# A new order of TensorE's filler products between the units of two attentions

### What is the reference?

```python
def _L0_xattn_ref(x, context, ln_gamma, ln_beta, Wq, Wkv, Wo, bo, mask):
    ...
    q = xn @ Wq
    kv = context @ Wkv
    k, v = jnp.split(kv, 2, axis=-1)
    ...
    dots = jnp.einsum('bhnd,bhmd->bhnm', q, k) * scale
    dots = jnp.where(mask, dots, -jnp.inf)
    attn = jax.nn.softmax(dots, axis=-1)
    out = jnp.einsum('bhnm,bhmd->bhnd', attn, v)
    ...
    return out @ Wo + bo

def _L1_xattn_ref(x, context, context_mask, Wq, Wk, Wv, Wo):
    ...
    scores = jnp.einsum('bhid,bhjd->bhij', q, k) * scale
    ...
    attn = jax.nn.softmax(scores, axis=-1)
    out = jnp.einsum('bhij,bhjd->bhid', attn, v)
    ...
    return out @ Wo
```

### What was edited?

The three dictionaries of each attention are rewritten, and `STATS` moves from turn 3 to 5 in the first attention and from 5 to 4 in the second. A turn may now lack an entry in `before_t`. No item, buffer, bank or semaphore is added or taken away.

In the first attention the last x tile stays in turn 1 and no longer has q0 behind it; the queries move to turn 2 (q2), turn 5 (q1, q4, q0), turn 6 (q5) and turn 7 (q3, q7, q6), v0 stands ahead of T in turn 2, k1 ahead of T in turn 7, the turned o stands behind PV, and two of the projections (turns 0 and 6) move behind T or PV. In the second attention x0 stands ahead of T in turn 0, x1 and x2 ahead of T in turn 1, v0 and x3 behind PV there, k0 ahead of the projection in turn 4, q3 in turn 6 behind the turned o, and turn 7 has no item.

```diff
             if L == 0:
-                before_t = {0: ["wo"], 1: ["x2"], 2: ["wo"], 3: ["q1"], 4: ["wo"], 5: ["q3"], 6: ["wo"], 7: ["q6"]}
-                after_t = {0: ["o", "x0"], 1: ["o", "x3"], 2: ["o"], 3: ["o", "q2"], 4: ["o"], 5: ["o", "q4"],
-                           6: ["o", "q5"], 7: ["o", "q7"]}
-                after_pv = {0: ["x1"], 1: ["q0"], 2: ["v0"], 4: ["k0"], 6: ["k1"], 7: ["v1"]}
+                before_t = {1: ["x2"], 2: ["wo", "v0"], 4: ["wo"], 5: ["q1", "q4"], 6: ["q5"], 7: ["k1"]}
+                after_t = {0: ["wo", "x0", "x1"], 1: ["x3"], 5: ["q0"], 7: ["q3"]}
+                after_pv = {0: ["o"], 1: ["o"], 2: ["q2", "o"], 3: ["o"], 4: ["o", "k0"], 5: ["o"], 6: ["o", "wo"],
+                            7: ["q7", "q6", "o", "v1"]}
             else:
-                before_t = {0: ["wo"], 1: ["x2"], 2: ["wo"], 3: ["q0"], 4: ["wo"], 5: ["q1"], 6: ["wo"], 7: ["q3"]}
-                after_t = {0: ["o", "x0"], 2: ["o"], 4: ["o"], 5: ["q2"], 6: ["o"]}
-                after_pv = {0: ["x1"], 1: ["x3"], 2: ["v0"], 3: ["k0"]}
-            STATS = 3 if L == 0 else 5
+                before_t = {0: ["wo", "x0"], 1: ["x1", "x2"], 2: ["wo"], 3: ["q0"], 4: ["k0", "wo"], 5: ["q1"],
+                            6: ["wo"]}
+                after_t = {0: ["o"], 2: ["o"], 4: ["o"], 6: ["o", "q3"]}
+                after_pv = {1: ["v0", "x3"], 5: ["q2"]}
+            STATS = 5 if L == 0 else 4
...
-                fillers(before_t[n])
+                fillers(before_t.get(n, []))
```

### Where does the old version spend its time?

How to read it: one execution, slowest core, us unless ns; L and a number is a source line. 1 busy time by engine, 2 the same in 40 slices (tenths; PEclk the granted TensorE clock), 3 DMA queues, 4 the chain that set the end, 5 groups by cost and what they waited for, 6 DMA issues and landing times.

```text
span 2317.6 us, 34536 instructions
## 1 busy us (share of the span) xinstructions
PE 1963.1 (85%) x13752; PEld 1118.5 (48%) x13752; DVE 1601.6 (69%) x2485; ACT 1054.3 (45%) x1463; POOL 546.4 (24%) x524
## 2 busy tenths in 40 slices
PE   2589999999997499999999948999999278999997
PEld 2355566566664344444444425666666133444443
DVE  5476677667675755544445446878888669999997
ACT  2243433443333443322233324555554468778773
POOL 0122222122220000111000011222222015656665
PEclk9989999999997599999999979999999689999998
DMA  7000000000021100000000030000000100000000
GB/s 293 1 1 1 1 2 1 1 2 1 1 74 76 46 1 0 0 0 0 0 0 0 1 120 10 1 2 1 2 1 1 36 1 1 19 19 19 19 37 37
DMA packets 22278, 47.98 MB, mean 21 GB/s; under 512 B 4464, under 2 KB 4592, under 8 KB 20720
## 3 DMA queue, kind: packets, MB, share of 16 engines
q1 hardware_dynamic: 22144, 46.10, 5.4%
HBM read 37.71 MB, written 8.39 MB: 20 GB/s over the span
## 4 chain that ended last, share of the span: by engine, by line
PE 59%; DVE 26%; ACT 5%; issue 5%; POOL 3%; DMA 0%; ACTq 0%; POOLq 0%; SPq 0%; DVEq 0%
PE psum L1169 10%; PE psum L635 10%; PE psum L1155 10%; PE psum L553 9%; PE psum L603 3%; PE psum L592 3%; DVE work_mem L1731 2%; DVE w_mem L1739 2%; PE psum L576 2%; PE psum L616 2%; DVE work_mem L1722 2%; PE psum L1609 2%; PE psum L1597 2%; POOL work_mem L835 2%; PE psum L564 1%
## 5 line engine op out<-in xcount | busy, mean ns | idle before, releaser
L835 POOL TENSOR_TENSOR work_mem<-work_mem 128x616 f32<-128x616 f32 x128 | 155.8, 1217 | 681.7 <-DVE work_mem L736 681.7
L553 PE MATMUL psum<-work_mem,w_mem 128*128 128x512 f16 x1152 | 278.3, 394 | 25.7 <-DVE work_mem L773 25.7
L1597 PE MATMUL psum<-w_mem 128*128 128x512 f16 x1024 | 250.3, 392 | 39.2 <-DVE work_mem L1731 37.7
L635 PE MATMUL psum<-w_mem,work_mem 128*128 128x512 f16 x1152 | 271.1, 392 | 2.8 <-DVE work_mem L791 2.8
L699 ACT ACTIVATE work_mem<-psum 77x1024 f16<-77x1024 f32 x128 | 130.6, 1020 | 274.2 <-PE psum L603 273.8
L1169 PE MATMUL psum<-w_mem,work_mem 128*128 128x512 f16 x1024 | 232.0, 389 | 17.1 <-DVE work_mem L1230 17.1
L1155 PE MATMUL psum<-work_mem,w_mem 128*128 128x512 f16 x1024 | 241.9, 379 | 0.0
L1846 POOL TENSOR_TENSOR work_mem<-work_mem,ctxT 128x512 f32<-128x512 f32 x120 | 182.3, 1550 | 27.9 <-DVE ctxT L1772 15.0
L553 PEld LDWEIGHTS psum<-work_mem,w_mem 128*128 128x128 f16 x1152 | 114.4, 101 | 153.8 <-DVE work_mem L773 27.2
L1597 PEld LDWEIGHTS psum<-w_mem 128*128 128x128 f16 x1024 | 99.3, 100 | 169.1 <-DVE work_mem L1731 52.2
L635 PEld LDWEIGHTS psum<-w_mem,work_mem 128*128 128x128 f16 x1152 | 114.7, 101 | 135.4 <-issue 15.6
(11 more groups left out here) (247 smaller groups left out, 3490.2 us busy)
## 6 DMA issues: line engine op xcount, KB each, us to landing
x_sb<-in_x SPq DMA_DIRECT2D x8, 1024.0 KB, 14.3
out_x<-x_sb SPq DMA_DIRECT2D x8, 1024.0 KB, 4.3
w_mem<-in_w_fc SPq DMA_DIRECT2D x1, 4096.0 KB, 14.8
work_mem<-in_w_proj SPq DMA_DIRECT2D x1, 4096.0 KB, 12.5
work_mem<-in_w2T SPq DMA_DIRECT2D x4, 1024.0 KB, 10.4
work_mem<-in_L_wkv SPq DMA_DIRECT2D x1, 3072.0 KB, 14.1
w_mem<-in_w1T SPq DMA_DIRECT2D x3, 1024.0 KB, 7.0
work_mem<-in_L_wq SPq DMA_DIRECT2D x1, 2048.0 KB, 7.7
```

The source lines that it names most:

```text
L553: last = pe.matmul(psum[:, bank(p), :], wq[:, wi, k, j * P:(j + 1) * P], xT[:, xi, k, :], start=(n == 0), stop=(n == 3 * KC - 1))
L635: last = pe.matmul(psum[:, bank(p), :], oT[:, t % 2, oi, c, :], wo[:, wi, c, :], start=(n == 0), stop=(n == 3 * OC - 1))
L835: pool.tensor_tensor(e[:, g0 % 2], e[:, g0 % 2], mx[:, g0 % 2].unsqueeze(2).to_broadcast([P, 8, NKEY]), ALU.subtract).then_inc(less, 1)
L1597: last = pe.matmul(psum[:, g % FB, :], w["w1"][:, n % KC, m * P:(m + 1) * P], xT[:, b % 2, n // KC, n % KC, :], start=(n == 0), stop=(n == ...
```

### What were the times without the change?

| | |
|---|---|
| median of 3 runs | 2319.92 us (2319.48 to 2320.5) |
| profiled execution, its own time | 2319.44 us |
| its span in the trace | 2317.6 us |
| TensorE busy (matmuls) | 1963.1 us, 85% |
| VectorE busy | 1601.6 us, 69% |
| ScalarE busy | 1054.3 us, 45% |
| GpSimd busy | 546.4 us, 24% |
| first attention, by the windows of the trace | about 80 to 750 us |
| second attention | about 1375 to 1830 us |

### Faster or slower?

Run time went down by 3.5%.

The kernel after takes 2238.52 us (median of 4 runs, 2237.0 to 2241.59) against 2319.75 us before, a ratio of 0.9651 with a 95% interval of 0.9634 to 0.9668: 81 us less. The prediction was 2276 us with a range from 2261 to 2297.

What follows compares the result with a forecast made beforehand. The prediction took TensorE to set the pace, with only its idle time movable: 29 + 11 + 9 = 49 us, less about 5 us for new waits, gives 44 us less, 2276 us, range 2261 to 2297.

Steps and rivals of the forecast that it cites:

- TensorE sets the pace: Both attentions: TensorE busy 70.63 of 75 us and 56.69 of 60 us; with instructions unchanged, only its idle time can move.
- the sum took each wait at its idle time: Both attentions: removed idle waits added as 29 + 11 + 9 = 49 us, before a deduction for new waits.
- 25.7 us for the first q: First attention: first q's 8 waits for VectorE's split of the last x tile, one per sequence, should go: 25.7 us.
- 11.0 us for the last q of the second attention (q3): Second attention: the next sequence's scores wait 11.0 us for q3; q3 comes a unit earlier, so this should go.
- half of the small waits: Half gained of 7.2 us (first attention, x tiles) and of 17.5 us (second: divided values, x split, added mask).
- The deduction of 5 us for new waits in bare turns: Turn 3 of the first, turn 7 of the second attention: almost bare units make short new waits, about 5 us, estimated.
- The rival of the prediction: Both attentions: VectorE falls behind at scores and turned e, 7 us new waits per sequence, ending at 2340 us; slower: 0.07.

### Why was the prediction right in direction and too small in size?

**The main cause of the outcome.** The kernel became 81 us faster because the waits of TensorE behind its own fresh products went, and with the longest of them stretches at half clock. The largest part is a single one: the first q product of each sequence of the first attention stood right behind the last x tile, with only the values of a unit between, and waited for VectorE's split of that tile, 3.65 us in six of eight sequences. With this q product and the value product (v0) of the next turn exchanged in the old order, and nothing else changed, the kernel took 2282.3 us, 37.5 us less. The new order as a whole, with the statistics of the norm where they were, took 2259.4 us, 60.3 us less. The move of the statistics gave the other 21 us. By attention, the first fell from 649.1 to 599.7 us and the second from 426.8 to 394.6.

**That TensorE sets the pace, so that the change can only move its idle time,** was right in the first half and wrong in the second. The kernel after has a window of 75 us of the first attention in which TensorE is busy for 75.00 us, VectorE for 56.12 us. But its busy time changed as well.

**The step that failed: the sum took each wait at its idle time.** It added 25.7 us for the first q, 11.0 us for the last q of the second attention (q3) and half of the small waits to 49 us. TensorE's idle time fell by 50.8 us, but the time of the profiled execution by 27.1 us more, since the same 13752 matmuls took 1936.0 us in place of 1963.1. Behind a wait of 3.65 us a q product took 4.20 us and not 2.75, at a granted clock of 0.66 over 5 us; in another sequence a window of 5 us behind this wait had 0.50. Over the whole kernel the granted clock stood at half for 54.0 us less than before, and half of that is 27.0 us. That the waits bring this about was shown by filling them with junk matmuls, products whose result the next one overwrites. With 16 of them ahead of the first q and the order untouched, the q product took 2.75 us again, and the real products of the first attention about 587 us, where they took 605.5 before and 586.8 with the new order. With 12 there and 6 ahead of the scores that wait for q3 the whole kernel took 2300.0 us, 20.8 us less than before, although it did 144 matmuls more, and its real work was shorter by about 20 of the 27.1 us. The other 7 us were not brought back by the run that filled both. The prediction had named the granted clock of 0.97 to 0.98 and put no price on it, though 2 to 3% off full clock in windows of 75 and 60 us is 1.5 to 1.8 us in each. A steady sequence took 78.6 and 51.3 us, so this is about 1.5 us per sequence and 24 us in the sixteen sequences, an estimate from the rows that the prediction had.

**That the idle sum came out near is in part luck.** It priced the moves of the products alone. With these moves and the statistics left at their old turns, idle time fell by 30.5 us, not 49, and busy time by 30.0 us. The other 20.3 us of idle time came from the statistics, which were not in the sum.

The Trainium skill, "TensorE: Matmul & The Clock Gate", Part 1, gives two states of the clock that follows TensorE's activity, 1.2 and 2.4 GHz. The trace agrees: a 5 us window behind the wait has 0.50, the steady one of the new order 1.00, and the means between, as 0.66, are stretches that hold both. The same page of the Trainium skill, in its section on HAM oscillation (HAM is its name for what watches the activity), tells of waits for DMA that throw TensorE back to the lower level at every tile; here the same is seen with waits for other engines.

**The step that was left out: the statistics.** The prediction had no term for the move of the norm's statistics to other turns. It was worth 21 us in the new order and 15.6 us alone in the old one. What the trace shows is not only the 3 us of VectorE but what follows on GpSimd: with the statistics in turn 3 of the first attention, its reciprocal roots stood ahead of the subtraction of the maxima, which began 2.6 us after the maxima were there (364.73 against 362.15 us). ScalarE's exponentials waited for it, the copy of a finished turned output tile (o) waited behind them, and a q product waited 1.33 us for the bank of that tile. With the statistics in turn 5 the delay is as long (301.05 against 298.49 us), but TensorE has a projection of 5.34 us meanwhile and does not wait. That the roots and not VectorE's 3 us make the wait is read from the trace; no run moved them alone. In the second attention of the old order the move left the wait for q3 at 1.42 us and took away the one of 0.61 us just ahead of it, and the product behind took 2.75 in place of 4.14 us.

**The deduction of 5 us for new waits in bare turns** did not come true in the kernel after: turn 7 of the second attention has no item, and a steady window of 60 us there has 0.3 us of idle time in all. But such waits did appear without the move of the statistics. With q3 moved alone the values waited 1.28 us in place of 0.61, and only 12.9 us were gained. With the whole new order and the old statistics the values waited 9.8 us in the second attention in place of 6.2, and q products 9.8 us for a bank in the first. So the fear was sound for the moves of the products, and it is the changed turns of the statistics that take these waits away.

**Half of the small waits** was near: the x tiles' 7.2 us in the first attention fell to 2.9, and the 17.5 us of small waits in the second to 7.5. What is left lies at the ends of the attentions; in the steady part of the first the x tiles' 0.72 us per sequence went entirely.

**The rival of the prediction**, that VectorE at 70 to 81% load falls behind and makes 7 us of new waits per sequence, did not happen. VectorE's share rose to 56.12 of 75 us and 53.80 of 60 us because the same work fits in less time, and TensorE hardly waited for it. The time of 2340 us does not follow from those 7 us either: in eight sequences they are 56 us against the 49 gained, which gives about 2327 us, and in sixteen they are 112 us and give about 2383.

**What stays open.** The new order with the old statistics has 22.8 us beyond the one exchange (60.3 less 37.5). They lie in the second attention, which took 404.0 us in place of 426.8, while the first took 611.3 us against 609.5 with the exchange alone. The q3 move by itself brought the second to 413.6 us; how the remaining 10 us divide among the places of x, v, k and q2 was not run. Nor was the exchange run together with the moved statistics, so whether the first attention needs any of its other moves is not known.

### What carries over to other kernels?

Price a wait of TensorE as its idle time plus what the work behind it loses at the lower clock; look for matmul groups that take longer right behind a wait, since that loss stands as busy time. Junk matmuls in a free bank, put ahead of the wait, show this part by itself without moving anything, if what they add beyond the wait is counted. Watch also for work that the change moves besides the products: here the statistics were a quarter of the gain and had no term in the sum. And ask what stands ahead of a copy in its engine's list: a small job on one engine (here the roots of the norm on GpSimd) can hold the exponentials, through them a finished copy, and through its bank a product two engines away.

### What did the hardware show that was not expected?

- Waits much shorter than the 3.65 us one went with the lower clock too. In the second attention of the kernel before, 0.61 us and, 0.8 us after its end, 1.43 us were followed by a projection of 4.14 us in place of 2.75. With the statistics moved, 0.85 us and, some 7 us later, 1.42 us were followed by one of 2.75 us, though the idle time of a sequence was nearly the same. With q3 moved, 0.48 and 1.28 us, 1.1 us apart, were followed by one of 2.75 us as well. The runs do not show which pattern of waits brings the clock down, only that the length of a single wait does not tell it.
- More work made the kernel faster: 144 matmuls of 512 columns added in the waits, 36 us of TensorE's time, took 20.8 us off.
